# A gated recurrence with a two-layer network: one residual step on VectorE moved ahead of one hidden step

**Profiler page.** The page is one execution under the profiler, slowest core; times in us unless marked ns, Lnnn a source line. Parts: engine busy times, 40 slices in busy tenths (PEclk is TensorE's granted clock), DMA queues, the critical chain, the costliest instruction groups (busy, mean ns, idle before and its releaser), DMA issues.

```text
span 421.1 us, 7762 instructions
## 1 busy us (share of the span) xinstructions
PE 406.6 (97%) x2699; PEld 307.3 (73%) x2699; DVE 369.7 (88%) x782; ACT 321.5 (76%) x604; POOL 301.3 (72%) x318
## 2 busy tenths in 40 slices
PE   7999999999979999999999999999999999999992
PEld 5899997788637867777686777767677686766651
DVE  2798888977388999999999999999999999999675
ACT  1257775455467697989889898988989889797981
POOL 6476674525596979797797978879797798673524
PEclk9999999999989999999999999999999999999997
DMA  7965450001201031323334132242313334231222
GB/s 227 345 223 146 122 135 2 1 2 35 68 0 50 8 92 53 53 67 84 112 79 114 50 101 99 53 127 74 101 51 100 101 59 137 56 102 44 58 101 101
DMA packets 43896, 37.19 MB, mean 88 GB/s; under 512 B 35504, under 2 KB 37296, under 8 KB 43856
## 3 DMA queue, kind: packets, MB, share of 16 engines
q1 hardware_dynamic: 42528, 35.66, 30.2%
q0 software_dynamic: 272, 0.66, 0.5%
q10 hardware_dynamic: 1056, 0.36, 0.3%
HBM read 19.90 MB, written 8.39 MB: 67 GB/s over the span
## 4 chain that ended last, share of the span: by engine, by line
PE 87%; DVE 6%; ACT 3%; issue 2%; POOL 1%; DVEq 0%; POOLq 0%; ACTq 0%
PE bank L1085 25%; PE bank L1073 25%; PE bank L935 11%; PE bank L899 7%; PE bank L848 5%; PE bank L910 5%; PE bank L824 4%; PE bank L841 3%; PE bank L832 1%; ACT bank L686 1%; ACT hid L694 1%; DVE xg_lo L1216 1%; PE bank L854 1%; DVE xg_hi L1212 1%; POOL hu_lo L440 1%
## 5 line engine op out<-in xcount | busy, mean ns | idle before, releaser
L1073 PE MATMUL bank<-xT,w1s 128*128 128x512 f16 x512 | 128.3, 383 | 1.9 <-DVE xT L1445 1.6
L1085 PE MATMUL bank<-w2s,hid 128*128 128x256 f16 x1024 | 125.4, 273 | 0.6 <-DVE gT L1463 0.5
L1085 PEld LDWEIGHTS bank<-w2s,hid 128*128 128x128 f16 x1024 | 98.7, 98 | 30.8 <-issue 4.3
L686 ACT ACTIVATE bank<-bank,b_col,alpha 128x512 f32<-128x512 f32 x128 | 96.8, 757 | 15.3 <-PE bank L1073 15.2
L1450 DVE SCALAR_TENSOR_TENSOR hid<-bank,small,hid 128x512 f16<-128x512 f32 x128 | 94.6, 741 | 13.9 <-ACT hid L694 13.7
L694 ACT ACTIVATE hid<-bank,small 128x512 f16<-128x512 f32 x128 | 86.5, 692 | 17.9 <-PE bank L1085 16.7
L1073 PEld LDWEIGHTS bank<-xT,w1s 128*128 128x128 f16 x512 | 47.6, 98 | 45.7 <-issue 4.5
L633 ACT ACTIVATE hu<-bank 64x128 f32<-64x128 f32 x103 | 27.9, 271 | 45.1 <-PE bank L848 42.4
L453 POOL TENSOR_TENSOR ys_lo<-gT,ys_hi 128x512 fp32r<-128x512 f32 x30 | 38.3, 1278 | 25.8 <-ACT ys_hi L659 25.8
L469 POOL TENSOR_TENSOR gT<-x_rows,b_row 128x1024 f32<-128x1024 f32 x16 | 38.0, 2377 | 8.4 <-DMA xT<-gT 8.4
L440 POOL TENSOR_TENSOR hu_lo<-hu,hu_hi 64x512 fp32r<-64x512 f32 x30 | 38.0, 1268 | 7.7 <-ACT hu_hi L681 5.6
(11 more groups left out here) (161 smaller groups left out, 820.9 us busy)
## 6 DMA issues: line engine op xcount, KB each, us to landing
x_load<-in_L_attn_x SPq DMA_DIRECT2D x16, 512.0 KB, 3.6
gT<-in_L_attn_x SPq DMA_DIRECT2D x15, 512.0 KB, 3.9
out_rows<-gT SPq DMA_DIRECT2D x15, 512.0 KB, 3.5
gT<-in_L_ffn_w SPq DMA_DIRECT2D x2, 1024.0 KB, 7.5
gT<-in_L_attn_x SPq DMA_DIRECT2D x4, 128.0 KB, 2.8
out_rows<-gT SPq DMA_DIRECT2D x2, 256.0 KB, 2.2
xT<-gT SPq DMA_TRANSPOSE x28, 3.2
w_gate<-in_L_attn_W_gate ACTq DMA_DIRECT2D x1, 256.0 KB, 6.8
```

The lines of the kernel that those rows point to most:

```text
L686: nc.scalar.activation(bank[which][:, :], bank[which][:, :], ACT.Gelu, bias=b1_col[:, c:c + 1], scale=alpha1[:, c:c + 1]).then_inc(s_gelu, 1)
L1073: done = nc.tensor.matmul(bank[which][:, :], w1s[:, c, k, :], x1T[:, n, :, part, :, k, :], start=(k == 0 and part == 0), stop=(k == KD - 1 ...
L1085: done = nc.tensor.matmul(bank[tile // 2][:, tile % 2 * DM:(tile % 2 + 1) * DM], hid[:, c % 3, part, tile * P:(tile + 1) * P], w2s[:, :, c ...
```

**Old kernel.**

| what | value |
|---|---|
| median of three runs | 423.03 us (420.59 to 423.05) |
| the profiled execution's own time | 423.05 us |
| its span in the trace | 421.1 us |
| TensorE (PE) busy | 406.6 us, 97% |
| VectorE (DVE) busy | 369.7 us, 88% |
| ScalarE (ACT) busy | 321.5 us, 76% |
| GpSimd (POOL) busy | 301.3 us, 72% |
| TensorE's share of the chain that ended last | 87% |

**Computes.**

```
u = x @ W_in + b_in;  g = sigmoid(x @ W_gate + b_gate)
h_t = tanh(h_{t-1} @ A + u_t @ Bm);  y_t = h_t @ C.T + u_t @ D.T
y_t = g_t * y_t + (1 - g_t) * x_t
x1 = layernorm(x + (y @ W_out + b_out + x))
h  = gelu(x1 @ binarize(w1).T + b1)            # 8 chunks c of 128 hidden columns
out = layernorm(x1 + (h @ binarize(w2).T + b2))
```

**Modification.** In VectorE's `iteration(n)`, `x1_lo(n + 1, 0)` is issued before `hidden_lo(n, 2)` and no longer after it. `x1_lo(n + 1, 1)` keeps its place. Nothing else differs.

```diff
                 if due(n + 1):
                     first_norm(n + 1, 1)
+                    x1_lo(n + 1, 0)
                 if due(n):
                     hidden_lo(n, 2)
                 if due(n + 1):
-                    x1_lo(n + 1, 0)
                     x1_lo(n + 1, 1)
                 if due(n):
                     hidden_lo(n, 3)
```

**Estimate beforehand.** The prediction took TensorE to set the pace: a stall of 0.42 us before hidden 5 in each of 14 iterations made 5.9 us. Taking slightly less than that sum, it forecast 428.3 us, range 424.8 to 430.8.

**Outcome.** Change in run time: +0.78%.

The changed kernel took 425.54 us in the median of seven runs (423.74 to 426.90), against 421.36 us (420.59 to 423.14) for the kernel before in as many. The ratio is 1.0078, with a 95% interval of 1.0055 to 1.0101: slower by 0.8%, or 3.3 us. It compares the mean of all 32 executions of the changed kernel on record (425.07 us) with the mean of the seven before (421.79 us); the two medians lie 4.2 us apart, since both kernels scatter by over 2 us. Much of the scatter goes with TensorE's granted clock, as a share of full speed and a mean over the run: the changed kernel took 425.8 us in the mean at 0.990 or 0.991 (15 runs) and 424.1 us at 0.994 to 0.996 (14 runs), and the kernel before, when it was run again with the experiments, 422.7 us at 0.990 (5 runs) and 420.9 us at 0.994 or 0.995 (6 runs). At like clock the difference is 3.1 and 3.2 us.

What follows compares the result with a forecast made beforehand.

Steps and rivals of the forecast that it cites:

- TensorE sets the pace in this stage, and has no room: Network stage: TensorE's two large groups of matmuls sat idle for only 0.2 and 0.1 us in over 230 us.
- The swap delays hidden 5 by way of chunk 2's low part: VectorE's low part of chunk 2 ends at about 263.45, not 262.81 us; hidden 5 refills the accumulator it reads.
- The stall is not won back: VectorE's chain starts anew from a TensorE result, so the whole loop shifts and waits again in the next iteration.
- The earlier transpose brings nothing: The first half's transposing DMA and copy start some 0.65 us sooner, but no matmul waits for them: no gain.
- The size of the stall, 0.64 - 0.33 + 0.11 = 0.42 us: Before hidden 5: delay 0.64 us, margin 0.33 us, plus 0.11 us for signal and unhidden load; about 0.42 us.
- 14 stalls alike: Over the loop's 14 iterations the stall recurs: 14 x 0.42 = 5.9 us.
- The time: Whole kernel: 428.3 us, range 424.8 to 430.8, taking slightly less than the 5.9 us sum.
- slower by over 1%: Outcome for the whole kernel's time, given a chance of 0.64; within 1% had 0.32, faster by over 1% 0.04.

**Why the prediction was right in mechanism and wrong in size.**

The main cause: moving the x1 step ahead of the low part of hidden chunk 2 makes that part end 0.60 us later on VectorE. TensorE's hidden 5, the matmuls that refill the accumulator which this part reads, then starts 0.22 us late in each iteration. The period of the loop went from 18.20 to 18.42 us; over the loop and its tail this makes 3.2 us in the trace, against a measured ratio of 1.0078 (1.0055 to 1.0101), 3.3 us.

- **TensorE sets the pace in this stage, and has no room.** Right. The loop's period rose by the full stall. With two x1 steps ahead of the low part, the stall was 0.99 us, the period 0.98 us longer, and the kernel took 435.18 us.
- **The swap delays hidden 5 by way of chunk 2's low part.** Right. The weight loads of hidden 5 waited for it 12 times in 12 iterations, where they had not waited once in the kernel before. When a different VectorE step of 0.66 us took the same place, the kernel took 1.011 times as long as before, so it's the length of what stands ahead that counts and not which step.
- **The stall is not won back.** Right, for the reason given: the chain starts from a TensorE result, crosses ScalarE and VectorE and ends in TensorE.
- **The earlier transpose brings nothing.** Right for TensorE: no wait of TensorE was for it in this trace. With another step in the moved one's place, the transpose was issued 1.72 us behind ffn_out 1 (the matmuls just ahead of hidden 5), later than the 1.05 us of the kernel before, and the period grew by 0.28 us, no more than the stall of hidden 5.
- **The size of the stall, 0.64 - 0.33 + 0.11 = 0.42 us.** This is the step that failed; it was 0.22 us. The prediction took the start of hidden 5's weight load as the deadline, a margin of 0.33 us. It then added the 0.11 us by which the load ran ahead of its matmul, for the signal and for a load that is no longer hidden. The rows have it otherwise: after a wait the matmul began 0.01 us behind its load (262.97 and 262.98), and ffn_out 2 followed hidden 5 by 0.87 us in both kernels. Those 0.11 us were part of the margin. With only half of the step ahead, the load was 0.06 us later than before relative to the matmuls ahead of it, the matmul was on time to 0.01 us, the period stayed at 18.20 us, and the kernel took 1.001 times as long (0.9983 to 1.0037). The margin was up to the matmul. Counted from the start of ffn_out 1, the low part ended at 0.43 and the matmul began at 0.87 us, which leaves 0.44 us, and 0.38 us without the 0.06 us from the end of the VectorE step to the matmul. And the step displaced was 0.60 us from start to start, while half of the 1.28 us that the row gives for two is 0.64 us, because neighbouring steps overlap by 0.08 us. So the stall is 0.60 - 0.38 = 0.22 us. Of the 0.20 us too much, 0.11 us is the load's lead left out of the margin, 0.05 us the difference between the 0.11 us put in for signal and load and the 0.06 us that was paid, and 0.04 us the length of the step.
- **14 stalls alike.** Close: twelve periods grew by 0.22 us each, the thirteenth by 0.43 us, and what follows the fourteenth iteration's start by about 0.13 us. In the thirteenth, ffn_out 1 starts 4.07 us behind VectorE's first L1456 step and not 4.26 us, so the margin is 0.19 us smaller. The last 0.13 us is not traced to a wait.
- **The time.** The forecast of 428.3 us was worked out from a median of 423.03 us; the measured 425.54 us lies in the range of 424.8 to 430.8 us. But seven runs of the kernel before had a median of 421.36 us, so the increase says more than the time: 5.3 us were forecast, slightly less than the sum of 5.9, and 3.3 us came, and the case it held likeliest, slower by over 1%, was not the one that came.

That the matmul did not wait for its load to be complete fits the page "TensorE: Matmul & The Clock Gate" of the Trainium skill, whose section "Architectural detail: the array is 16× 32×32, not 1× 128×128" states that a matmul can begin before its weight load is complete, and that the queue can pull loads ahead of running matmuls. The starts in the trace agree with both: the load led by 0.11 us when nothing held it, and by 0.01 us, far less than its own 98 ns, when a wait did.

**What to carry to other kernels.**

In a loop like this one, where the bottleneck engine has no idle time, putting a step ahead of another on a second engine costs the length of the moved step less the margin of the consumer that now comes later, once per iteration, and nothing where the margin is the longer one (half of the step ahead: 1.001 times the time). Measure that margin to the consumer's matmul and not to its prefetched weight load, and take a step's length from start to start. Before putting a step ahead of another, see that the bottleneck waits for what the moved step feeds: here TensorE did not wait for the transpose, so there was nothing to gain.

**What the runs showed of the hardware.**

- A matmul of 512 columns began 0.01 us after the start of its weight load when both had been held by a wait, in all three kernels that stalled; the load's 98 ns didn't show up in the stall.
- From the end of a VectorE step to the start of the weight load that waited for it passed 0.05 us (262.92 to 262.97), and 0.06 us to the matmul.
- A step on 128x256 in place of 128x512 took 0.33 us from start to start instead of 0.60, so cutting this step in two cost about 0.06 us, which VectorE had to spare (it still waited 0.40 us in the iteration).
